# Latent attention on one core: the low part of the latent result before the last row's transpose

### Which function is being tuned?

```python
q_lat = jnp.einsum('bshd,hdc->bshc', q_nope, wkv_b_h[:, :NOPE])
kv_cache = rmsnorm(kv_lat, kv_norm_w)
scores = (jnp.einsum('bshc,btc->bsht', q_lat, kv_cache) + jnp.einsum('bshr,btr->bsht', q_pe, k_pe)) * SCALE
causal = jnp.tril(jnp.ones((S, S), bool))
scores = jnp.where(causal[None, :, None, :], scores, NEG_INF)
attn = jax.nn.softmax(scores, axis=-1)
out_lat = jnp.einsum('bsht,btc->bshc', attn, kv_cache)
out = jnp.einsum('bshc,hdc->bshd', out_lat, wkv_b_h[:, NOPE:])
return out.reshape(B, S, N_HEADS * VDIM) @ wo.T
...
x = x + _L0_attn_ref(xn, ...) + _L0_ffn_ref(xn, L0_ffn_weight, L0_ffn_bias)
```

### Which lines change?

In VectorE's `slot`, the loop that calls `split_output` stands ahead of the turning of the previous slot's last row and the reciprocal of the row sums, where it stood behind them. This alters the order only where the split falls in unit 0 of a slot: in nearly all slots of chunks 0 and 2, and in a few at the changes of chunk. In chunks 1 and 3 the split falls in a later unit.

```diff
                 for u in range(units_of(s)):
                     if s < SLOTS:
                         copy_scores(g, unit_of_head(s, u))
+                    for old in (s - 3, s - 2):
+                        if 0 <= old < SLOTS and (s, u) == split_place(old):
+                            split_output(old)
                     if 1 <= s <= SLOTS and u == 0:
                         turn_row(head_of(s - 1), first_row(s - 1) + rows_of(s - 1) - 1)
                         if closes_head(s - 1):
                             invert(head_of(s - 1))
-                    for old in (s - 3, s - 2):
-                        if 0 <= old < SLOTS and (s, u) == split_place(old):
-                            split_output(old)
                     if g % 2 and g + 1 < HEADS:
```

### What does the profiler show before the change?

How to read it: one execution, slowest core, us unless ns; L and a number is a source line. 1 busy time by engine, 2 the same in 40 slices (tenths; PEclk the granted TensorE clock), 3 DMA queues, 4 the chain that set the end, 5 groups by cost and what they waited for, 6 DMA issues and landing times. The chain is left out here.

```text
span 1833.3 us, 28210 instructions
## 1 busy us (share of the span) xinstructions
PE 1715.3 (94%) x9326; PEld 1446.9 (79%) x9326; DVE 1211.6 (66%) x2801; ACT 849.0 (46%) x1358; POOL 1009.4 (55%) x635
## 2 busy tenths in 40 slices
PE   6999789888999999999999999989999999999996
PEld 5887577667777777778888888878888888888885
DVE  4765476656666776666676666767677666766763
ACT  4554344443444544444544445434544544554442
POOL 4674544443555555555556556554646555565654
PEclk9888899989999999999999999999999999999998
DMA  6995355563766656756555545565756565655553
GB/s 196 371 331 212 107 148 171 161 216 110 202 172 167 160 151 179 210 167 172 150 149 154 157 132 149 170 188 151 191 132 151 146 164 130 158 153 130 149 129 109
DMA packets 127680, 309.12 MB, mean 169 GB/s; under 512 B 29554, under 2 KB 42099, under 8 KB 126388
## 3 DMA queue, kind: packets, MB, share of 16 engines
q1 hardware_dynamic: 98784, 227.04, 43.7%
q10 hardware_dynamic: 28756, 80.35, 15.8%
HBM read 113.28 MB, written 34.60 MB: 81 GB/s over the span
## 5 line engine op out<-in xcount | busy, mean ns | idle before, releaser
L1416 POOL TENSOR_TENSOR pT<-pT,pT_h 128x1024 fp32r<-128x1024 f32 x320 | 689.3, 2184 | 415.2 <-ACT pT_h L1322 413.2
L1196 DVE TENSOR_SCALAR_CACHE_REDUCE probs<-p_score 128x512 f32<-128x512 f32 (+3 forms) x640 | 382.2, 603 | 371.7 <-PE p_score L1124 225.9
L1301 ACT ACTIVATE probs<-probs,neg_max 128x128 f32<-128x128 f32 (+15 forms) x256 | 307.6, 1202 | 449.7 <-DVE neg_max L1202 399.4
L1322 ACT ACTIVATE pT_h<-pT 128x1024 fp32r<-128x1024 f32 x320 | 291.2, 963 | 241.9 <-PE p_out L1144 175.1
L1218 DVE STREAM_TRANSPOSE turned<-probs 128x1024 f32<-128x1024 f32 (+7 forms) x384 | 341.8, 916 | 40.6 <-ACT probs L1301 36.1
L1144 PE MATMUL p_out<-pT_h,V_h 128*128 128x256 f32 (+3 forms) x1024 | 301.3, 294 | 22.7 <-POOL pT L1416 22.6
L1144 PE MATMUL p_out<-pT,V_h 128*128 128x256 f32 (+3 forms) x1024 | 303.2, 296 | 0.0
L1144 PE MATMUL p_out<-pT_h,V_l 128*128 128x256 f32 (+3 forms) x1024 | 302.8, 296 | 0.0
L1124 PE MATMUL p_score<-Kp,qp_h 128*128 128x512 f32 (+3 forms) x640 | 236.8, 370 | 16.8 <-POOL qp_l L1408 16.7
L1124 PE MATMUL p_score<-Kn_h,q_h 128*128 128x512 f32 (+3 forms) x640 | 241.2, 377 | 3.5 <-DVE q_l L1241 3.0
L1124 PE MATMUL p_score<-Kn_l,q_h 128*128 128x512 f32 (+3 forms) x640 | 234.5, 366 | 0.0
(11 more groups left out here) (135 smaller groups left out, 2348.4 us busy)
## 6 DMA issues: line engine op xcount, KB each, us to landing
pT<-turned SPq DMA_DIRECT2D x384, 128.0 KB, 3.5
Wq<-wq_scr ACTq DMA_DIRECT2D x63, 512.0 KB, 4.4
Wv<-wv_scr SPq DMA_DIRECT2D x63, 512.0 KB, 3.8
pT<-turned SPq DMA_DIRECT2D x192, 112.0 KB, 3.8
pT<-turned SPq DMA_DIRECT2D x192, 96.0 KB, 2.6
pT<-turned ACTq DMA_DIRECT2D x128, 128.0 KB, 3.9
Wp<-wp_scr SPq DMA_DIRECT2D x31, 512.0 KB, 4.8
pT<-turned SPq DMA_DIRECT2D x192, 80.0 KB, 2.8
```

The costliest lines, as they stand in the source:

```text
L1196: dve.tensor_scalar(probs[row % ROW_RING][:, b * CW:b * CW + width], p_score[n % SCORE_RING][:, 0:width], SCALE, LOWEST, ALU.mult, ALU.max ...
L1301: act.activation(probs[row % ROW_RING][:, 0:width], probs[row % ROW_RING][:, 0:width], ACT.Exp, bias=neg_max[p][:, i:i + 1], scale=1.0, ac ...
L1322: act.activation(high.rearrange("p r t i q -> p r t (i q)"), low.bitcast(F32).rearrange("p r t i q -> p r t (i q)"), ACT.Copy).then_inc(p_ ...
L1416: pool.tensor_tensor(low.rearrange("p r t i q -> p r t (i q)"), low.bitcast(F32).rearrange("p r t i q -> p r t (i q)"), high.bitcast(F32). ...
```

### How fast was the old version?

| | |
|---|---|
| median of 3 runs | 1843.85 us |
| profiled execution, span | 1833.3 us |
| TensorE matmul busy | 1715.3 us (94%) |
| VectorE busy | 1211.6 us (66%) |
| ScalarE busy | 849.0 us (46%) |
| GpSimd busy | 1009.4 us (55%) |
| `o_l`, line 1245 | 96 times |
| transposes, line 1218 | 384 instructions, 341.8 us, mean 916 ns |

### What was expected?

The prediction took TensorE to bound the kernel in chunks 0 and 2. From 1843.85 us it took off 10 gained in chunk 2 and added 3 lost in chunk 0, about 1837 us, with a range of 1829 to 1846.

### Did it help?

Change in run time: -0.37%.

The kernel after takes 1835.08 us (median of 10 runs, 1832.37 to 1842.51), the kernel before 1844.99 us (10 runs, 1839.24 to 1849.12). The ratio is 0.9963 with a 95% interval of 0.9945 to 0.998, which is 6.8 us less (3.7 to 10.1); the medians alone lie 9.9 us apart. The two profiled executions have almost the same span, 1833.3 us before and 1833.6 after: that of before is a quick one of its kind, as a timed execution takes some 2 us more than its span (1835.66 for 1833.6 in the profiled one after) and the ten of before start at 1839.24. So the spans are not compared, but stretches of them.

A forecast was written before the change was run, and what follows sets the result against it.

The forecast's parts named there:

- 10 us gained: Chunk 2 and its turn to chunk 3: 7 x 1.18 + 1.8 us of TensorE's wait for the low part goes.
- 3 us lost: Chunk 0: six or so slots not held by the rotary sum give back 0.5 to 0.66 us each.
- The low part can start right after the first score copy: Chunk 2, slot shown: low part starts at about 1058.14 in place of 1059.96; TensorE's 1.18 us wait goes.
- The wait recurs only where a head's result is projected in a slot without a rotary product: Chunk 2: about seven such slots; from 850 to 1262 us the wait is 11.2 us in 8 pieces.
- Seven times 1.18 us, plus 1.8 at the turn to chunk 3: Chunk 2: seven waits of 1.18 us go; the longest, 2.9 us at the turn, loses only 1.8.
- GpSimd has half a microsecond left over: Chunk 2: GpSimd's first group, started at 1058.94, has that slack over the earlier TensorE, so little is given back.
- In chunk 0 the later transposes delay ScalarE's issue of its transfers: Chunk 0: transposes come 0.66 us later, ScalarE's high parts follow; TensorE already waits 10.4 us in 11 pieces for GpSimd.
- Chunks 1 and 3 hardly change.: Chunks 1 and 3: hardly any change, with no term in the net sum.

### Why was the prediction right?

The forecast was 1837 us, a net 7 us less, with 1829 to 1846 as range; the kernel takes 1835.08 us where it took 1844.99, and the ratio of 0.9963 stands for 6.8 us less (3.7 to 10.1). The main cause of the gain is that TensorE no longer waits for the low part of the latent result in chunk 2: that wait fell from 11.2 us to 1.2 us, and chunk 2 from head 34 to head 48 from 406.7 to 395.0 us. With the new order from chunk 2 on alone, the kernel gains 11.0 us (ratio 0.994, 0.9916 to 0.9963).

That the net of 7 us meets the measured 6.8 so closely is in part luck. Both terms of the forecast were too small: 10 us gained where chunk 2 alone gave 11.0, and 3 us lost where chunk 0 alone cost 6.8. The two parts measured alone add up to 4.2 us less, inside the interval of 3.7 to 10.1 but near its end.

- "The low part can start right after the first score copy, since ScalarE's high part is ready." Right. In the slot shown after the change it starts at 1065.33 us, when that copy ends, and TensorE starts the projection 0.04 us after the start of the mask product, where it was 1.41 us before.
- "The wait recurs only where a head's result is projected in a slot without a rotary product." Right but for one slot, the last but one of chunk 2, where the rotary product comes a unit later and TensorE waited 1.18 us as well. With the new order in the even slots alone, chunk 2 takes 395.8 us; in the odd ones alone the wait stays at 11.1 us.
- "Seven times 1.18 us, plus 1.8 at the turn to chunk 3, about 10 us." The mechanism was right and the first term was mis-sized, for two reasons. Each slot with this wait gave 1.4 us and not 1.18, as a pair of heads went from 27.60 to 26.20 us: the idle time is counted from the modelled end of the matmul ahead, while the distance from start to start shrank from 1.41 to 0.04 us. And there are eight of them in chunk 2, the first just ahead of the 850 us from which the forecast counted (it gave 0.4 us in the trace of after and 1.4 with the new order from chunk 2 on alone). At the turn to chunk 3 the wait went from 2.91 to 1.21 us, 1.7 us, as forecast. Heads 34 to 48, with seven of the eight slots and the turn, gave 11.4 us by their first score copies.
- "GpSimd has half a microsecond left over, so little is given back." Right: TensorE's waits for it in chunk 2 are 0.8 us before and 0.9 after.
- "In chunk 0 the later transposes delay ScalarE's issue of its transfers, then its high parts, GpSimd and TensorE, but only in the half of the slots where no rotary sum holds GpSimd; six slots of 0.5 to 0.66 us, 3 us back." The chain and the slots were right, and so was the size of this term: slots without a rotary product took up to 0.6 us more (15.07 to 15.66 us), and the five that count 2.5 us together; slots with one stay at 13.72 where the clock does not fall. With the new order in the even slots of chunk 0 alone the kernel takes 3.9 us more (ratio 1.0021, 1.0001 to 1.004), in the odd ones alone the ratio is 0.9989 (0.9966 to 1.0012).
- With the new order in chunk 0 alone, however, the kernel takes 6.8 us more (1.0037, 1.0017 to 1.0056), and the term of 3 us lies just below that interval. The forecast had no term for the clock. TensorE stands idle for some 1.5 us for GpSimd before the value products of an odd slot there, and in some of these slots the granted clock then falls from its upper level (2.4 GHz) to the lower (1.2 GHz) for 3.4 us; such a slot takes 15.28 us in place of 13.72. The trace of before has two such falls from 230 to 400 us, that of after five. With the old order in even slots, four more traces have four, two, four and five; with the new one, all three have five. The mean granted clock of the timed runs points the same way: 0.973 with the new order in chunk 0 alone, 0.975 before. So one or two falls of 1.56 us each may belong to the change. With the 2.5 us this makes 4 to 5.6 us, inside the interval of the 6.8 us (3.1 to 10.3); it is suggested by few traces and not shown.
- "Chunks 1 and 3 hardly change." Right for chunk 3, which took 516.3 us before and 516.4 after from its third slot to its last. For chunk 1 it stays open: heads 14 to 34 took 461.2 us where they took 456.6, but the traces with the old order in chunk 0 lie between 456.6 and 462.0 among themselves, and those with any part of the new one between 458.8 and 462.1.

The Trainium skill (TensorE: Matmul & The Clock Gate, Part 1) says that the array runs at either 1.2 or 2.4 GHz, depending on how busy it has been, and that the number of slow matmuls differs from run to run of one kernel. The traces agree: in chunk 0 a stretch of 3.4 us at 0.50 begins between 0.4 us before and 0.8 us after the end of TensorE's idle time of 1.5 us, and one and the same order there shows two falls or four.

The Trainium skill (DMA: Bandwidth & Descriptors, Anatomy of one DMA — SWDGE (gpsimd) path) also says that a wait on a semaphore is done by the issuing sequencer before the transfer is sent, and not by the DMA engines. The section is on transfers that GpSimd issues; the trace agrees for those of ScalarE: it issues nothing until the transposes end, and starts at 1.14 us or 1.73 us after the slot's first copy. Beyond this the trace shows that its next computation starts 0.10 us after the 2.63 us in which the four transfers are issued.

### What carries over to other kernels?

When one operation is moved ahead of another on an engine, two consumers change places: ask for each, stage by stage, what its other gates are. Here the projection was gated by the moved result in chunk 2 but by a weight load in chunk 0, and the operation pushed back had slack in chunk 2 but stood at the head of a chain of three engines in chunk 0, so the same swap gains 11.0 us in one stage and costs 6.8 in the other. Compare stages and not spans where the clock moves: the two profiled spans were nearly equal, 1833.3 and 1833.6 us, while chunk 2 took 11.4 us less, chunk 0 took 7.0 more, and the stage between them, with almost the same order, 4.9 more. And measure a stage by an operation that the change does not move: the reciprocals, which it moves, overstated the two differences by 0.3 and 0.6 us.

### What did the runs show that was not expected?

- A trace can name the wrong releaser. In the even slots of chunk 0 the weight load of the projection is put down to `o_l` with the old order, although `o_l` had ended 0.85 us before and the weights had landed 0.06 us before; with the new order the same wait has no name:

```profile
310.58 0.30 PEld L1156 LDWEIGHTS p_result<-Wv,o_h 128*128 128x128 f32 x2 [0.91 <-DVE o_l L1245]
```

- The same code in chunk 0 gave stages of 199.4 to 203.4 us with the old order, with two to four falls of the clock. When the clock fell in one pair of heads it mostly fell in the next pairs as well, at nearly the same point of the odd slot, 8.6 to 9.8 us after its first copy.
- A shorter wait can also spare a fall of the clock. Five traces have the old order at the turn to chunk 3 and with it TensorE's wait of 2.9 us for the low part. In four of them the granted clock fell to 0.50 within a microsecond of the end of that wait, and the slot took 19.6 to 20.8 us; in the fifth, that of the kernel before, it did not fall, and the slot took 18.0. In the three traces with the new order there the wait is 1.1 to 1.2 us, the clock did not fall, and the slot took 16.2 to 16.3. So the gain of chunk 2 may be larger in many timed runs than in the pair of traces; eight traces suggest it and do not show it. With the new order in chunk 0 alone, for instance:

```profile
1245.81 0.73 PE L1156 MATMUL p_result<-Wv,o_h 128*128 128x512 f32 x2 [2.91 <-DVE o_l L1245]
```

```profile
1246.50:1249.90 3.40, 3.40 (x10) 2.63 (x9) 1.45 (x3) 0.00 (x0) 3.40 (x3) 0.51 0.94 230
```

Granted clock (the third number from the end) in the five falls of the kernel after in chunk 0:

```profile
268.10:271.50 3.40, 3.40 (x9) 2.88 (x10) 1.70 (x3) 1.30 (x3) 2.94 (x3) 0.51 0.44 154
298.90:302.30 3.40, 3.40 (x9) 2.92 (x10) 1.70 (x3) 1.34 (x3) 2.93 (x3) 0.50 0.48 154
329.60:333.00 3.40, 3.20 (x8) 2.78 (x9) 1.70 (x3) 1.58 (x3) 2.93 (x4) 0.50 0.50 154
360.30:363.70 3.40, 3.06 (x8) 2.70 (x9) 1.70 (x3) 1.74 (x5) 2.93 (x4) 0.50 0.47 157
391.00:394.40 3.40, 2.97 (x8) 2.61 (x9) 1.70 (x3) 1.82 (x5) 2.94 (x4) 0.50 0.51 159
```
